# A low-rank operand of the first feed-forward, moved into the last units of the attention before it

## The chip, the cores and the metric

The kernel runs on one core of one Trainium2 chip. The metric is device time in microseconds of one execution; lower is better. The engines are TensorE (PE in the profile, PEld for its weight loads), VectorE (DVE), ScalarE (ACT), GpSimd (POOL) and SyncE (SP), which issues the transfers. Each works through its own instructions in order and waits on semaphores for the others.

## The reference

Two transformer layers over x of shape (2, 512, 512), each an attention and a feed-forward with a layer norm ahead and the input added behind. All is float32. What bears on this change is the first layer's feed-forward, whose three linear maps have a weight that is tiled four times and a low-rank correction of rank 2:

```python
def _qlora_linear(x, wq, A, B):
    w = jnp.tile(wq, (1, 4))
    return x @ w.T + (x @ A.T @ B.T) * 0.5
gate = jax.nn.silu(_qlora_linear(x, w1q, a1, b1))
up = _qlora_linear(x, w3q, a3, b3)
return _qlora_linear(gate * up, w2q, a2, b2)     # hidden width 1376
```

The first layer's attention has 32 heads of width 16 over 8 key heads, with a causal mask.

## The kernel before, in words

The program is four stages in a row: attention 0 (a projection part and an attending part, `attend0`), feed-forward 0 (`feed_forward0`), attention 1, feed-forward 1. Each stage is a block in which every engine has its own list of instructions; a stage begins for an engine when all have ended the one before. Within a stage the order on each engine is written out by hand; there is no planner.

To keep float32 precision on TensorE, every operand is split in a high part (a ScalarE copy that rounds) and a low part (a subtraction of the two, on VectorE or GpSimd), and a product is made of three matmuls: high by high, high by low, low by high.

**`attend0`** runs over eight units u = 0 to 7, a pair of key heads of one sequence each; PAIRS = 4, so u = 4 to 7 are the second sequence. Each loop iteration (L1472 on TensorE, L1688 on VectorE, L1825 on ScalarE) mixes the scores and maxima of unit u with the weighting of unit u - 1. VectorE takes the score maxima (`maxima`, L243 and L1600), GpSimd splits them in two parts for the next product (`put_maxima`, L1909 and L1911), VectorE's maximum two tiles on waits for that; ScalarE makes exponentials (L1783) and their high halves (L1792), GpSimd the low halves (L1938), twenty in a unit. In u = 5 and 6 the first sequence's output projection is laid in between. The rotated keys of a token tile lie in pieces of tensors that the feed-forward uses later: tile 3 of the first sequence in the second half of `f_lo`. TensorE last reads them when it turns the keys of unit 3 (L1350).

**`feed_forward0`** exploits the tiling of the weight: the normalised input, turned so that its 512 columns lie on the partitions, is summed over its four quarters by eight matmuls with an identity (`make_fold`, L2290), then split into `f_hi` (ScalarE, L2046) and `f_lo` (VectorE, L2187). There are two sequences, b = 0 and 1, and twelve tiles of 128 hidden columns each. A tile is a gate product and an up product (`up_base`, L2270 to L2272) with their low-rank terms (`up_lora`, L2314), a silu on ScalarE (L2057), the product on VectorE (`multiply`, L2204, from the one up bank, which TensorE may fill again only then), its split (L2063, L2208), and the down products with the second low-rank operand (`lora_down`, L2330 and L2334).

The low-rank terms need two small operands spread over the partitions. `a_st` (128 x 512) holds the four rows of a1 and a3 in four groups: a clear (L2219), a copy that repeats `a_raw` into all groups (L2072), and a subtraction that makes the last group the low part (L2222). `down_rank` (L2280 to L2282) multiplies it with the normalised input; from the result VectorE picks the rows of a1 and of a3 (`t_stack`, L2177 and L2181), and `up_lora` waits for them. `a2_st` (128 x 1536) is the same for a2: a clear (L2224), a ScalarE copy (L2081), a GpSimd subtraction (L2147), first needed by `lora_down(0)`. The trace leaves digits out of names and so shows both as `f_a_st`; the number of elements tells them apart.

While tiles 0 to 3 of the first sequence run, the normalised rows of the second are made beside them (VectorE L140, TensorE L186, ScalarE L170, VectorE L153), GpSimd sums products by quarters (`add_quarter`, L2134 and L2137) and makes the low parts of the weights for the later tiles (`weights_low`, L2123), which the fifth tile waits for.

The stage's lists before the loop are: ScalarE: copy of `a_st`, square root, `f_hi`. VectorE: clear and subtraction of `a_st`, variances, clear of `a2_st`, `f_lo`, `t_stack(0)`. TensorE: `make_fold(0)`, `down_rank(0)` after a wait for `a_st`, `up_base` of the first gate and up.

Of the kernel before, what the change touches and what calls it, by code (L numbers as in the profile page):

```python
# [13 lines left out]
F32 = mybir.dt.float32  # L14
F32R = mybir.dt.float32r
BF16 = mybir.dt.bfloat16
ALU = mybir.AluOpType
ACT = mybir.ActivationFunctionType
AX_X = mybir.AxisListType.X

P = 128
B, T, D = 2, 512, 512
KT = D // P
# [7 lines left out]
R = 2  # L31
# [1211 lines left out]
def attend0(nc, m, inp):  # L1243

    NU = B * NG // 2
    PAIRS = NG // 2
# [21 lines left out]
    with ExitStack() as ctx:  # L1268
# [17 lines left out]
        late_summed, late_hi_done, late_ready = (sem(n) for n in ("late_summed", "late_hi_done", "late_ready"))  # L1286
        next_ln = LayerNorm(nc, m, ctx, "n1a", None, count=QT, ring=1, turns=[None])
# [291 lines left out]
        def _(dve):  # L1579
# [102 lines left out]
            nc.vector.memset(k_rows[0:64, 0, 1, :].bitcast(F32), 0.0).then_inc(zeroed, 1)  # L1682
            def late_low():

                dve.wait_ge(late_hi_done, 1)
                query_low(nc, m, NT - 1, m.late_a).then_inc(late_ready, 1)

            for u in range(-1, NU + 1):  # L1688
                first = 2 * (u - PAIRS - 1) if u in (PAIRS + 1, PAIRS + 2) else None
                tail = u == NU  # L1690
                maxima(u, 1, 0, 1)
# [73 lines left out]
        def _(act):  # L1765
# [58 lines left out]

            for u in range(-1, NU + 1):  # L1825
                first = 2 * (u - PAIRS - 1) if u in (PAIRS + 1, PAIRS + 2) else None
                ahead = 2 * (u - PAIRS) if u in (PAIRS, PAIRS + 1) else None
# [136 lines left out]

def feed_forward0(nc, m, inp, ahead):

    NR = FQP // P
    GROUPS = 4
# [7 lines left out]
    with ExitStack() as ctx:  # L1976
# [6 lines left out]
        a_st = sb("a_st", [P, KT, P], F32R)  # L1983
# [16 lines left out]
        cleared, a_hi_done, a_ready, loaded_a2, loaded_d = (sem(n) for n in (  # L2000
            "cleared", "a_hi_done", "a_ready", "loaded_a2", "loaded_d"))
# [12 lines left out]

        def group(x, g, n):

            return x[:, :, 32 * g:32 * g + n]

        def all_groups(x, n):

            return x.rearrange("p k (g n) -> p k g n", g=GROUPS)[:, :, :, 0:n]

        def repeated(x):

            return x.unsqueeze(2).to_broadcast([P, x.shape[1], GROUPS, x.shape[2]])

# [12 lines left out]
        def _(act):  # L2039
# [4 lines left out]
            def f_high(b):  # L2044
                act.wait_ge(f_made, b + 1)
                nc.scalar.activation(m.f_hi[:, b * T:(b + 1) * T], fold(b)[:, :], ACT.Copy).then_inc(f_hi_done, 1)  # L2046
# [24 lines left out]
            act.wait_ge(cleared, 1)  # L2071
            nc.scalar.activation(all_groups(a_st[:, :, :], 2 * R), repeated(m.a_raw[:, :, :]), ACT.Copy).then_inc(a_hi_done, 1)  # L2072
            ln.roots(act)
            f_high(0)
            for b in range(B):
                for n in range(NM):
                    silu(b, n)
                    if b == 0 and n == 0:
                        act.wait_ge(loaded_a2, 16)
                        act.wait_ge(cleared, 2)  # L2080
                        nc.scalar.activation(all_groups(a2_st[:, :, :], R), repeated(a2_raw[:, :, :]),  # L2081
                                             ACT.Copy).then_inc(a2_hi_done, 1)
# [89 lines left out]
        def _(dve):  # L2172
# [46 lines left out]
            nc.vector.memset(a_st[:, :, :].bitcast(F32), 0.0).then_inc(cleared, 1)  # L2219
            dve.wait_ge(a_hi_done, 1)  # L2220
            at = group(a_st, GROUPS - 1, 2 * R)
            nc.vector.tensor_tensor(at, m.a_raw[:, :, :], at.bitcast(F32), ALU.subtract).then_inc(a_ready, 1)  # L2222
            ln.variances(dve)
            nc.vector.memset(a2_st[:, :, :].bitcast(F32), 0.0).then_inc(cleared, 1)  # L2224
            f_low(0)
            t_stack(0)
            for b in range(B):
                for n in range(NM):
# [7 lines left out]
                    if b == 0 and n < QT:  # L2236
                        ln.rows(dve, n)
                    if b == 0 and n == QT + 1:
                        t_stack(1)
# [28 lines left out]
        def _(pe):  # L2268
# [90 lines left out]
            pe.wait_ge(a_ready, 1)  # L2359
# [3 lines left out]
            for b in range(B):  # L2363
                for n in range(NM):
                    k = NM * b + n
# [203 lines left out]
def program(nc, inp, out, phases=("attn0", "ffn0", "attn1", "ffn1")):  # L2569

    with ExitStack() as ctx:
# [28 lines left out]
        m.a_raw, m.pick = fsb("a_raw", [P, KT, 2 * R]), fsb("pick", [P, 2])  # L2600

# [164 lines left out]
```

## Time and profile before

| | |
|---|---|
| time, median of 3 runs | 1386.53 us (1384.92 to 1388.66) |
| the profiled execution | 1384.06 us, of which the span from the first to the last instruction is 1382.3 |
| mean granted TensorE clock, as a share of full | 0.996 |
| TensorE busy | 1335.8 us, 97% of the span |
| its weight loads | 1067.4 us, 77% |
| VectorE | 1004.6 us, 73% |
| ScalarE | 716.5 us, 52% |
| GpSimd | 699.4 us, 51% |

The numbers count from the span's start. Attention 0's attending part ends and feed-forward 0 begins near 325.5 us. Busy shares are means over stages with different limits, so what an edit is worth is read from the timeline around it. In a timeline an operation that is held by another engine's use of a shared resource shows as a longer operation, and a wait for a semaphore as idle time ahead of it, in brackets with the instruction that ended it.

### The profile page before, as it was taken

To read this page: it belongs to the slowest core of one execution; us is meant where nothing else is said; L and a number is where in the kernel's file an instruction comes from. 1 tells how busy PE (TensorE), PEld (TensorE's weight loads), DVE (VectorE), ACT (ScalarE), POOL (GpSimd) and SP (SyncE) were. 2 spreads that over 40 slices of the span, in tenths; PEclk is the share of its full clock that TensorE was granted. 3 is DMA by queue.
4 is the path that set the end of the run, shared out by engine and by line. 5 is a ranking of instruction groups with operands and counts; after the bars stand their busy time and mean duration, and the time that the engine had idled before them with its cause. 6 is when DMAs were issued, how large, how long until landed. Compare 5 with 4: busy or idle time off the path is not lost. (4 is left out here: it accounts for less than half of the span.)

```text
span 1382.3 us, 20259 instructions
## 1 busy us (share of the span) xinstructions
PE 1335.8 (97%) x6731; PEld 1067.4 (77%) x6731; DVE 1004.6 (73%) x2372; ACT 716.5 (52%) x1560; POOL 699.4 (51%) x619
## 2 busy tenths in 40 slices
PE   8899999988998999999999999999999999799999
PEld 5666667755776788888888888888888888688887
DVE  8888888867677877787778777877877788622422
ACT  3488887775443644454545444544455446333332
POOL 5689997873545433542444334424434441154552
PEclk9999999999999999999999999999999999999999
DMA  4000000101102110110111101101001010133332
GB/s 144 1 1 1 2 1 2 32 16 54 39 1 76 32 38 9 39 39 16 31 32 31 39 8 32 46 16 32 31 27 36 9 46 0 47 101 92 92 99 79
DMA packets 64950, 50.72 MB, mean 37 GB/s; under 512 B 5776, under 2 KB 54288, under 8 KB 64592
## 3 DMA queue, kind: packets, MB, share of 16 engines
q1 hardware_dynamic: 64848, 49.43, 12.4%
q8 instruction: 55, 0.90, 0.3%
q14 instruction: 47, 0.39, 0.1%
HBM read 47.32 MB, written 2.10 MB: 36 GB/s over the span
## 5 line engine op out<-in xcount | busy, mean ns | idle before, releaser
L1938 POOL TENSOR_TENSOR a_p_lo<-a_prob,a_p_hi 128x512 fp32r<-128x512 f32 x160 | 203.0, 1295 | 22.8 <-ACT a_p_hi L1792 21.9
L243 DVE CUSTOM_DVE_ANT_0 a_score<-a_score,mask_w 128x384 f32<-128x384 f32 (+3 forms) x384 | 196.4, 557 | 9.5 <-PE a_score L1386 4.7
L737 ACT ACTIVATE a_pt_hi<-a_ring 128x512 fp32r<-128x512 f32 x160 | 93.9, 596 | 163.2 <-PE a_ring L421 163.2
L890 POOL TENSOR_TENSOR a_rot_a<-a_rot_a,a_rot_b 128x512 f32<-128x512 f32 x79 | 102.5, 1297 | 147.7 <-DVE a_rot_b L599 147.7
L728 ACT ACTIVATE a_prob<-a_score,a_nmax 128x128 f32<-128x128 f32 (+3 forms) x256 | 132.0, 529 | 57.9 <-DVE a_nmax L243 57.8
L364 PE MATMUL a_xo<-h_hi,w_both 128*128 128x512 f32 x384 | 151.3, 394 | 2.6 <-PEq L1976 2.5
L366 PE MATMUL a_xo<-h_hi,w_both 128*128 128x512 f32 x384 | 150.8, 393 | 0.0
L365 PE MATMUL a_xo<-h_lo,w_both 128*128 128x512 f32 x384 | 150.1, 391 | 0.0
L2565 POOL TENSOR_TENSOR w_both<-raw,w_both 128x512 fp32r<-128x512 f32 (+2 forms) x63 | 87.0, 1407 | 116.0 <-ACT w_both L2509 115.9
L895 POOL TENSOR_TENSOR a_p_lo<-a_rot_a,a_p_hi 128x512 fp32r<-128x512 f32 x79 | 102.1, 1293 | 65.7 <-ACT a_p_hi L754 65.7
L579 DVE TENSOR_TENSOR a_pt_lo<-a_ring,a_pt_hi 128x512 fp32r<-128x512 f32 x160 | 108.5, 686 | 32.1 <-ACT a_pt_hi L737 31.2
L573 DVE TENSOR_SCALAR a_prob<-a_prob,a_rinv 128x128 f32<-128x128 f32 (+3 forms) x256 | 107.8, 463 | 4.8
L1792 ACT ACTIVATE a_p_hi<-a_prob 128x512 fp32r<-128x512 f32 x160 | 99.1, 630 | 18.9 <-PE a_cbank L1424 16.9
L364 PE MATMUL a_xo<-a_wo_hi,a_c_hi 128*128 128x512 f32 x256 | 102.7, 401 | 1.4 <-DVE a_c_lo L584 1.4
L754 ACT ACTIVATE a_p_hi<-a_rot_a 128x512 fp32r<-128x512 f32 x79 | 49.7, 630 | 104.5 <-POOL a_rot_a L890 104.5
L905 POOL TENSOR_TENSOR a_wo_lo<-raw,a_wo_hi 128x512 fp32r<-128x512 f32 x32 | 42.7, 1346 | 116.6 <-ACT a_wo_hi L779 116.6
L900 POOL TENSOR_TENSOR w_both<-raw,w_both 128x512 fp32r<-128x512 f32 x44 | 57.9, 1315 | 86.2 <-ACT w_both L765 86.2
L366 PE MATMUL a_xo<-a_wo_hi,a_c_lo 128*128 128x512 f32 x256 | 100.4, 392 | 0.0
L365 PE MATMUL a_xo<-a_wo_lo,a_c_hi 128*128 128x512 f32 x256 | 100.0, 390 | 0.0
L1783 ACT ACTIVATE a_prob<-a_turned 128x512 f32<-128x512 f32 x160 | 91.7, 588 | 9.5 <-PE a_turned L1408 4.6
L421 PE MATMUL a_ring<-ident,a_prob 128*128 128x128 f32 x640 | 93.6, 272 | 0.7 <-DVE a_pt_lo L579 0.5
L421 PEld LDWEIGHTS a_ring<-ident,a_prob 128*128 128x128 f32 x640 | 77.8, 140 | 17.9 <-DVE a_pt_lo L579 0.7
(380 smaller groups left out, 3644.3 us busy)
## 6 DMA issues: line engine op xcount, KB each, us to landing
raw<-in_L_gate_up_t SPq DMA_DIRECT2D x40, 256.0 KB, 3.1
raw<-in_L_attn_wq SPq DMA_DIRECT2D x32, 256.0 KB, 2.8
raw<-in_L_attn_wo SPq DMA_DIRECT2D x32, 256.0 KB, 2.6
raw<-in_L_down_t SPq DMA_DIRECT2D x20, 256.0 KB, 2.6
raw<-in_L_attn_wk SPq DMA_DIRECT2D x8, 256.0 KB, 2.9
raw<-in_L_attn_wv SPq DMA_DIRECT2D x8, 256.0 KB, 2.9
out<-x SPq DMA_DIRECT2D x8, 256.0 KB, 2.4
x<-in_L_attn_x SPq DMA_DIRECT2D x3, 512.0 KB, 7.8
```

The source lines that it names most:

```text
L243: return nc.vector.tensor_tensor_reduce(scores, scores, m.mask_w[:, T - n:T], -1.0, LARGE, ALU.add, ALU.min, to)
L364: nc.tensor.matmul(out, l_hi, r_hi, start=start, stop=False)
L365: nc.tensor.matmul(out, l_hi, r_lo, start=False, stop=False)
L366: return nc.tensor.matmul(out, l_lo, r_hi, start=False, stop=stop)
L421: last = nc.tensor.transpose(ring[n % 2][:, h * P:(h + 1) * P], prob[i % 2][:, h, j * P:(j + 1) * P], m.ident[:, :])
L573: last = nc.vector.tensor_scalar(pr, pr, rinv[:, i % 2, h:h + 1], None, ALU.mult)
L579: nc.vector.tensor_tensor(pt_lo[:, n % NPT, :], ring[n % 2][:, :], pt_hi[:, n % NPT, :].bitcast(F32), ALU.subtract).then_inc(ring_read, 1)
L728: nc.scalar.activation(prob[i % 2][:, h, 0:n], score[e % NS][:, (h % per) * n:(h % per + 1) * n], ACT.Exp, bias=nmax[:, i % 2, h:h + 1], s ...
L890: nc.gpsimd.tensor_tensor(of_a, of_a, of_b, ALU.add).then_inc(summed, 1)
L895: nc.gpsimd.tensor_tensor(p_lo[:, u % 2, c, :], products(u, c)[0], p_hi[:, u % 2, c, :].bitcast(F32), ALU.subtract).then_inc(p_ready, 1)
L1792: nc.scalar.activation(p_hi[:, mm % NP, :], prob[:, mm % NE, :], ACT.Copy).then_inc(p_hi_done, 1)
L1938: nc.gpsimd.tensor_tensor(p_lo[:, mm % NP, :], prob[:, mm % NE, :], p_hi[:, mm % NP, :].bitcast(F32), ALU.subtract).then_inc(p_ready, 1)
```

## The change

`a_st` is no tensor of its own any more. It is the second half of `f_lo`, which the attention's keys have left by unit 4 and which the feed-forward fills only after the last product with `a_st`. Its three steps go into `attend0`: the clear on VectorE at the head of iteration u = 4, the copy on ScalarE at the head of u = 5, the subtraction on VectorE at the head of u = 6, each with its wait. In `feed_forward0` they are gone, with TensorE's wait for them. ScalarE's `f_hi` goes ahead of the square root. VectorE's clear of `a2_st` goes from ahead of `f_lo` to tile 0 of the loop, behind the first normalised row; ScalarE's copy of a2 goes from behind the silu of tile 0 to behind that of tile 1.

```diff
 # attend0, VectorE
+            def low_rank_down_low():
+                dve.wait_ge(a_hi_done, 1)
+                at = group(m.a_st, GROUPS - 1, 2 * R)
+                nc.vector.tensor_tensor(at, m.a_raw[:, :, :], at.bitcast(F32), ALU.subtract).then_inc(a_ready, 1)
...
             for u in range(-1, NU + 1):
+                if u == PAIRS:
+                    dve.wait_ge(keys_turned, PAIRS)
+                    nc.vector.memset(m.a_st[:, :, :].bitcast(F32), 0.0).then_inc(a_cleared, 1)
+                if u == PAIRS + 2:
+                    low_rank_down_low()
                 maxima(u, 1, 0, 1)
 # attend0, ScalarE
+            def low_rank_down_high():
+                act.wait_ge(a_cleared, 1)
+                act.wait_ge(m.a_loaded, 32)
+                nc.scalar.activation(all_groups(m.a_st[:, :, :], 2 * R), repeated(m.a_raw[:, :, :]), ACT.Copy).then_inc(a_hi_done, 1)
...
+                if u == PAIRS + 1:
+                    low_rank_down_high()
                 high(u - 1, 3, 1, 3)
 # feed_forward0
-        a_st = sb("a_st", [P, KT, P], F32R)
+        a_st = m.a_st
 # feed_forward0, ScalarE
-            act.wait_ge(cleared, 1)
-            nc.scalar.activation(all_groups(a_st[:, :, :], 2 * R), repeated(m.a_raw[:, :, :]), ACT.Copy).then_inc(a_hi_done, 1)
+            f_high(0)
             ln.roots(act)
-            f_high(0)
             for b in range(B):
                 for n in range(NM):
                     silu(b, n)
-                    if b == 0 and n == 0:
+                    if b == 0 and n == 1:
                         act.wait_ge(loaded_a2, 16)
-                        act.wait_ge(cleared, 2)
+                        act.wait_ge(cleared, 1)
                         nc.scalar.activation(all_groups(a2_st[:, :, :], R), repeated(a2_raw[:, :, :]),
                                              ACT.Copy).then_inc(a2_hi_done, 1)
 # feed_forward0, VectorE
-            nc.vector.memset(a_st[:, :, :].bitcast(F32), 0.0).then_inc(cleared, 1)
-            dve.wait_ge(a_hi_done, 1)
-            at = group(a_st, GROUPS - 1, 2 * R)
-            nc.vector.tensor_tensor(at, m.a_raw[:, :, :], at.bitcast(F32), ALU.subtract).then_inc(a_ready, 1)
             ln.variances(dve)
-            nc.vector.memset(a2_st[:, :, :].bitcast(F32), 0.0).then_inc(cleared, 1)
             f_low(0)
             t_stack(0)
...
                     if b == 0 and n < QT:
                         ln.rows(dve, n)
+                    if b == 0 and n == 0:
+                        nc.vector.memset(a2_st[:, :, :].bitcast(F32), 0.0).then_inc(cleared, 1)
 # feed_forward0, TensorE
             make_fold(0)
-            pe.wait_ge(a_ready, 1)
             down_rank(0)
 # program
+        m.a_st = m.f_lo[:, T:2 * T].rearrange("p (k n) -> p k n", k=KT)
```

## Rows read from the trace of the kernel before

**Rows 1.** Stretches: us, busy PE PEld DVE ACT POOL (instructions), clock, DMA, GB/s.

```profile
164.00:191.00 27.00, 26.85 (x151) 18.44 (x150) 22.87 (x64) 23.60 (x45) 26.32 (x28) 1.00 0.00 1
...
191.00:218.00 27.00, 26.75 (x146) 18.48 (x145) 20.42 (x52) 21.02 (x40) 22.09 (x24) 1.00 0.01 2
...
333.80:345.20 11.40, 10.12 (x47) 7.22 (x47) 10.38 (x19) 8.15 (x15) 7.72 (x5) 1.00 0.01 3
```

**Rows 2.** Timeline at the border: start, us, engine, line, operation, count [idle before <- releaser].

```profile
325.73 0.48 DVE L2219 MEMSET f_a_st<- 128x512 f32 x1 [0.46 <-PEq L1268]
...
326.25 0.26 ACT L2072 ACTIVATE f_a_st<-a_raw 128x64 fp32r<-128x64 f32 x1 [6.60 <-DVE f_a_st L2219]
...
326.54 0.18 DVE L2222 TENSOR_TENSOR f_a_st<-a_raw,f_a_st 128x16 fp32r<-128x16 f32 x1 [0.32 <-ACT f_a_st L2072]
...
327.59 1.34 DVE L2224 MEMSET f_a_st<- 128x1536 f32 x1 [0.39 <-DVE n_ve L102]
...
328.85 0.63 DVE L2187 TENSOR_TENSOR f_lo<-f_out,f_hi 128x512 fp32r<-128x512 f32 x1
...
329.53 0.19 PEld L2270 LDWEIGHTS f_gbank<-f_hi,w_both 128*128 128x128 f32 x1 [0.46 <-DVE f_lo L2187]
...
329.55 1.41 DVE L2177 TENSOR_SCALAR f_t_st<-f_tbank,pick 128x512 fp32r<-128x512 f32 x2
...
331.79 0.19 PEld L2314 LDWEIGHTS f_gbank<-f_t_st,b_st 128*128 128x128 f32 x1 [0.35 <-DVE f_t_st L2181]
```

**Rows 3.** Timeline of the stage before: a clear beside GpSimd.

```profile
52.50 1.29 POOL L1240 TENSOR_TENSOR wo_lo<-raw_wo,wo_hi 128x512 fp32r<-128x512 f32 x1
...
53.00 0.48 DVE L1157 MEMSET raw<- 128x512 f32 x1
```

**Rows 4.** Timeline of VectorE and GpSimd at the start of unit 4.

```profile
173.75 1.87 DVE L1600 TENSOR_REDUCE a_nmax<-a_score 128x2 f32<-128x512 f32 x3
...
175.69 0.20 POOL L1909 CAST w_both<-a_nmax 128x8 fp32r<-128x8 f32 x1
...
179.14 0.68 DVE L1623 CAST a_q_max<-a_qkbank 128x512 fp32r<-128x512 f32 x1
```

**Rows 5.** Timeline of GpSimd and VectorE at the start of unit 6.

```profile
233.34 3.78 POOL L1938 TENSOR_TENSOR a_p_lo<-a_prob,a_p_hi 128x512 fp32r<-128x512 f32 x3
...
235.19 1.87 DVE L1600 TENSOR_REDUCE a_nmax<-a_score 128x2 f32<-128x512 f32 x3
...
237.12 0.20 POOL L1909 CAST w_both<-a_nmax 128x8 fp32r<-128x8 f32 x1
...
238.07 0.57 DVE L243 CUSTOM_DVE_ANT_0 a_score<-a_score,mask_w 128x384 f32<-128x384 f32 x1 [1.01 <-PE a_score L1386]
```

**Rows 6.** Timeline: a four-element VectorE operation beside GpSimd.

```profile
279.06 1.29 POOL L1938 TENSOR_TENSOR a_p_lo<-a_prob,a_p_hi 128x512 fp32r<-128x512 f32 x1
...
279.15 1.20 DVE L111 TENSOR_TENSOR n1a_y<-n1a_y 128x4 f32<-128x4 f32 x1
```

**Rows 7.** Timeline of the feed-forward's first tiles.

```profile
333.78 0.63 ACT L2063 ACTIVATE f_p_hi<-f_prod 128x512 fp32r<-128x512 f32 x1
...
335.13 0.68 DVE L2204 TENSOR_TENSOR f_prod<-f_act_g,f_ubank 128x512 f32<-128x512 f32 x1
...
336.75 0.39 PE L2270 MATMUL f_ubank<-f_hi,w_both 128*128 128x512 f32 x1
...
337.66 0.39 PE L2330 MATMUL f_tbank<-f_p_hi,f_a_st 128*128 128x512 f32 x1
...
338.70 1.30 POOL L2137 TENSOR_TENSOR f_quarters<-f_quarters,f_prod 128x512 f32<-128x512 f32 x1 [1.13 <-DVE f_prod L2204]
...
339.14 1.41 DVE L2208 TENSOR_TENSOR f_p_lo<-f_prod,f_p_hi 128x512 fp32r<-128x512 f32 x1 [0.52 <-ACT f_p_hi L2063]
...
339.95 3.16 POOL L2123 TENSOR_TENSOR w_both<-raw,w_both 128x512 fp32r<-128x512 f32 x2
...
343.45 0.39 PE L2270 MATMUL f_ubank<-f_hi,w_both 128*128 128x512 f32 x1
```

More of the change, by code:

```diff
@@ L1286, in attend0 @@
         late_summed, late_hi_done, late_ready = (sem(n) for n in ("late_summed", "late_hi_done", "late_ready"))
+        a_cleared, a_hi_done, a_ready = (sem(n) for n in ("a_cleared", "a_hi_done", "a_ready"))
         next_ln = LayerNorm(nc, m, ctx, "n1a", None, count=QT, ring=1, turns=[None])
@@ L1962, in load_gate_up_part, with group, all_groups, repeated @@
     sp.dma_start(gate_up_raw(m, n), gate_up_part(src, n)).then_inc(loaded, 16)
+GROUPS = 4
+def group(x, g, n):
+    return x[:, :, 32 * g:32 * g + n]
+def all_groups(x, n):
+    return x.rearrange("p k (g n) -> p k g n", g=GROUPS)[:, :, :, 0:n]
+def repeated(x):
+    return x.unsqueeze(2).to_broadcast([P, x.shape[1], GROUPS, x.shape[2]])
 def feed_forward0(nc, m, inp, ahead):
     NR = FQP // P
-    GROUPS = 4
     LOW = slice(32, 64)
@@ L1998, in feed_forward0 @@
         FIRST = 8
-        cleared, a_hi_done, a_ready, loaded_a2, loaded_d = (sem(n) for n in (
-            "cleared", "a_hi_done", "a_ready", "loaded_a2", "loaded_d"))
+        cleared, loaded_a2, loaded_d = (sem(n) for n in ("cleared", "loaded_a2", "loaded_d"))
         w_loaded = m.w_loaded + [sem(f"w_loaded{n}") for n in range(EARLY, PARTS)]
@@ L2013, in feed_forward0 @@
         block = ctx.enter_context(nc.Block())
[L2015 to L2025, printed above, removed]
         @block.sync
```

## The prediction

> **What bounds the kernel now.** I read the share of busy time by engine first: TensorE leads and its granted clock stays at the upper of its two levels (2.4 GHz) in the stretches used here, so a microsecond counts only where it makes TensorE wait. I then read the table of stretches for the places that the change touches. Around the first attention's unit u = 4 TensorE and GpSimd are both busy for over 97% of the 27 us, VectorE 22.87 us; one unit later GpSimd has 5 us to spare and ScalarE 6 us [rows 1]. In the first tiles of the feed-forward VectorE is the busy one, 10.38 of 11.40 us, and TensorE has 10.12 us [rows 1]. Last I read the timeline of the border between the two stages and of the first tiles after it, looking at which instruction waits for which.
>
> At the border the reader is to see two chains. The down operand's chain is the clear (0.48 us), ScalarE's copy (0.26) and the subtraction (0.18), over at 326.72, while TensorE still makes the folded sum: nobody waits for its end. The second operand's clear (1.34) runs at 327.59 and keeps VectorE until 328.85, where the low part of the folded input starts; TensorE's first up projection has its weight load held for 0.46 us by that [rows 2]. But the first gate result is not set by the projection: it needs the rank's picked rows, which VectorE makes from 329.55 on, when TensorE's down products end, and TensorE waits 0.35 us for them at 331.79 [rows 2].
>
> **The change part by part.** Durations are of the profiled execution: 1384.06 us, a span of 1382.3 and 1.8 around it. It lies 2.5 us under the median of the timed runs, 1386.53.
>
> *Removed at the border.* The clear, copy and subtraction leave (0.92 us), the second clear moves away (1.34), and the folded input's high half goes ahead of the square root. The low half can start about half a microsecond earlier and the 0.46 us of waiting goes. What is late next is the pair of products that pick the rank's rows: they start when the down products end, at 329.55, and those follow the folded sum on TensorE without a gap, moved by nothing here. The projections that start sooner end in a longer wait at 331.79. I take 0; the bounds are −0.46 (all of the wait is won) and 0.
>
> *Clear in the attention (u = 4).* The nearest row for this shape is the old clear, 0.48 us. Four clears of 128x512 in the stage before ran beside GpSimd at the same 0.48; one lies wholly inside a 1.29 us subtraction [rows 3], so I add no contention. It goes ahead of the three reductions at 173.75 that end at 175.62. GpSimd's split of these maxima started at 175.69, right behind, and VectorE's next maximum waits for that split, so the whole queue behind moves by 0.48 us until VectorE's next pause [rows 4]. In it stands the copy at 179.14 that empties the query bank [rows 4], and TensorE's next transposes and the score bank behind them have only some tenths to spare. I take +0.3 of the 0.48, more than half because both engines are full; the bounds are 0 and +0.5 (GpSimd, held by the same 0.48, has no idle time to give).
>
> *Copy in the attention (u = 5).* One ScalarE copy, 0.26 us [rows 2], in a stretch where ScalarE is busy 21.02 of 27 us and GpSimd has slack [rows 1]. I take 0; without that cover it costs 0.26. Its waits (the clear, an early load) were met a unit earlier, so nothing queues behind them.
>
> *Subtraction in the attention (u = 6).* Alone it took 0.18 us [rows 2]. It now stands at 235.19, ahead of three reductions, and GpSimd is inside a row of three subtractions, 233.34 to 237.12, one per 1.26 us [rows 5]. A VectorE operation on 4 elements a partition with both inputs in SBUF took 1.20 us when it met such a subtraction, and ended with it, at 280.35 [rows 6]. So mine would wait for the one that ends at 235.86: 0.7 us instead of 0.18, at most 0.18 + 1.26 = 1.44. The reductions end 0.7 later, GpSimd's split moves from 237.12 to 237.8, and the maximum at 238.07, which had a pause of 1.01 us ahead of it, starts at about 238.35. I take +0.3; the bounds are 0 and +0.9.
> The Trainium skill says in "SBUF — State Buffer", section "Who interferes with whom", that a VectorE instruction with two SBUF inputs and a GpSimd instruction that reads SBUF exclude each other for a whole instruction, whichever issued first. The 1.20 us agrees; by a clear reading of 0.18 without that rule this term would be 0.
>
> *The second clear in its new place.* It stands behind the first normalised row and ahead of the second product, at 335.13. The old one held VectorE for 1.26 us until the next start [rows 2]. So the second product moves from 335.13 to 336.4 and ends at 337.07. Two things follow.
> First, TensorE's next up projection, at 336.75 [rows 7], needs that product: +0.37 for it.
> Second, ScalarE. Its copy of the second operand now sits behind the second gate and waits for the clear until 336.4. Queued behind it are the first product's high half, before at 333.78 [rows 7], now at 336.75 to 337.4, and the next normalised tile's high half. Meanwhile GpSimd gets the product it was waiting for at 337.1 and starts its sum of 1.30 us, so the low half of the first product meets it: that pairing stretched a low half to 1.41 us in the old run, where an operation of its shape took 0.68 [rows 7]. It would end near 339.0. The down product that TensorE did at 337.66 [rows 7] then comes at 339.05, +1.4. Behind it on VectorE stand a tile's low half, the next normalised row and the third product, three operations of the second product's kind (0.68 each, some 0.55 from start to start, as an estimate): the third product ends near 340.65.
> GpSimd waits for it: its next sum goes from 338.70 to 340.7, and the two weight subtractions behind it (3.16 us) from 339.95 to 342.3; they end near 345.4. TensorE needs the second of them at 343.45 [rows 7], which gives +2.0 by this path as well. Some comes back: VectorE had a pause of 0.52 us ahead of 339.14 and lost 0.7 us to the meeting there, and both are in the way of the late chain no more. I take +1.6. The bounds are +0.4 (only the direct wait) and +2.3 (all of GpSimd's lateness). Behind these tiles TensorE runs without such pauses, so the shift stays.
> The Trainium skill, "VectorE: DVE Perf Modes", section "Zero memsets can be issued as uint32 (trn2)", counts one cycle per element; at the 0.96 GHz of its specifications 1536 elements are 1.60 us, an estimate. The row says 1.34, and that is used; by the page the sum would be 0.26 higher.
>
> *Sum.* 0 + 0.3 + 0 + 0.3 + 1.6 = +2.2 us; outer bounds −0.46 + 0 + 0 + 0 + 0.4 = −0.1 and 0 + 0.5 + 0.26 + 0.9 + 2.3 = +4.0. On the profiled execution that is 1386.3, on the median 1386.53 + 2.2 = 1388.7.
>
> **The rivals.**
> A, no net effect: the moved clear falls into time that VectorE would have spent waiting for TensorE, so only the direct 0.37 is paid and the border gives it back: 1386.5. For it: VectorE does pause in these tiles. Against: the pause is 0.52 us, the clear holds 1.26, and it holds ScalarE too.
> B, faster: the border decides. If the first gate is set by the projection and not by the picked rows, the 0.46 us is won; if the stage's first tiles hide the clear, it is kept: 1386.53 − 0.46 = 1386.1, and with the old chain's 0.92 us as well, if the block's beginning moves with it, 1385.2. It decides from the point where the picked rows start before TensorE's down products end. Against: they start right behind them now.
> C, worse: both attention terms and the lateness of the weight subtractions are paid in full, +4.0: 1390.5. It decides where GpSimd has no idle time left between 175 and 195 and between 338 and 346. For it: 97% busy in the first. Against: five idle microseconds in the unit that follows.
> D, the clear of the attention does not land before it is read or a wait of it stalls a queue: the waits' events lie one unit or more ahead, so I give it next to nothing.
>
> **How the numbers follow.** The forecast gets 0.58, A 0.15, B 0.11, C 0.14, D and the unforeseen 0.02. The range runs from B's deeper end to a little beyond C, 1385.2 to 1391.2, since a median of few runs moves by about a microsecond too (the shown runs go from 1384.92 to 1388.66). About 0.3% (4.16 us) is what a measurement of this kernel can tell from no change: the sum is half of that. Faster by more, under 1382.4, has no case here: 0.03. Slower by more, over 1390.7, is C with a push: 0.10. Within: 0.87.
>
> **What would show it.** Right: the picked rows start no earlier against TensorE's first product of the stage than now, while the wait for the low half is gone; the first product's high half begins about 3 us later against the stage's start than before, and its low half is stretched beyond 1 us; TensorE waits near the third and fourth tile for rows or for weights, and the fifth tile's up projections come 1.5 to 2 us later; in the attention the moved subtraction takes well over 0.18 us and unit 6's score waits grow by some tenths. Wrong: if the first product's low half comes on time, the ScalarE queue argument fails; if the fifth tile is late by under 0.5 us, A or B holds; if the attention's length up to the border grows by over 1 us, C does.

## The result, and the profile after

The changed kernel takes 1388.28 us (median of 22 runs, 1387.13 to 1389.81), the kernel before 1385.53 (22 runs on the same chip, 1384.58 to 1388.66). The ratio is 1.0017 with a 95% interval of 1.0011 to 1.0023: slower by 2.4 us (1.5 to 3.2) by the ratio, by 2.75 by the medians. 1388.7 was predicted, +2.2 on the 1386.53 that three runs had given; what is compared is the difference.

Two stretches are compared from here on, each between two rows of one trace, so that where a stage begins does not matter. Each figure is of one record; records whose stretch holds the same instructions agree within 0.1 us in the table below (27.52 to 27.59 and 27.71 to 27.73 in unit 4, 28.15 to 28.19 and 30.48 to 30.55 in the feed-forward). "Attention" runs from the key copy of unit 1 to TensorE's first product of the folded sum (240.53 us before), and within it "unit 4" from one unit's key copy to the next (27.53 before). "Fold to seventh product" runs from that first product of the fold to VectorE's product of tile 6. The two ends of it, first in the kernel before:

```profile
325.59 1.15 PE L2290 MATMUL f_out<-h_hi,ident_r 128*128 128x512 f32 x4 [1.78 <-PEq L1268]
...
353.74 0.69 DVE L2204 TENSOR_TENSOR f_prod<-f_act_g,f_ubank 128x512 f32<-128x512 f32 x1 [0.88 <-ACT f_act_g L2057]
```

and in the changed one:

```profile
324.93 1.17 PE L2309 MATMUL f_out<-h_hi,ident_r 128*128 128x512 f32 x4 [1.78 <-PEq L1268]
...
355.41 0.69 DVE L2226 TENSOR_TENSOR f_prod<-f_act_g,f_ubank 128x512 f32<-128x512 f32 x1 [0.89 <-ACT f_act_g L2081]
```

That is 28.15 us before and 30.48 after: +2.33, and the later tiles keep it (to the 24th product 87.27 and 89.62). The attention grew from 240.53 to 240.83, of which 0.20 is in unit 4. Together +2.63, which is the measured difference within its interval. The profiled executions differ by more, 3.4 us of span (1382.3 and 1385.7): -0.96 in the first 58 us, +0.30 and +2.36 up to attention 1's first product, +0.99 behind it and +0.73 near 1165. In the first stretch no edited instruction lies, and what brings its difference is open; the last two are not shown to be the change's, and come back below.

The border after the change, the answer to [rows 2]:

```profile
327.04 0.60 ACT L2070 ACTIVATE f_hi<-f_out 128x512 fp32r<-128x512 f32 x1 [8.05 <-PE f_out L2309]
...
327.74 0.69 DVE L2209 TENSOR_TENSOR f_lo<-f_out,f_hi 128x512 fp32r<-128x512 f32 x1 [1.91 <-ACT f_hi L2070]
...
328.89 1.41 DVE L2199 TENSOR_SCALAR f_t_st<-f_tbank,pick 128x512 fp32r<-128x512 f32 x2 [0.46 <-PE f_tbank L2301]
...
331.13 0.19 PEld L2333 LDWEIGHTS f_gbank<-f_t_st,b_st 128*128 128x128 f32 x1 [0.66 <-DVE f_t_st L2203]
```

The picked rows start 3.96 us after the fold, as before, released by TensorE's down products. The low half comes earlier and nobody gains by it: the wait for the rows is 0.66 instead of 0.35.

VectorE's next maximum in unit 4 and TensorE's wait 17 us later, before:

```profile
176.19 0.57 DVE L243 CUSTOM_DVE_ANT_0 a_score<-a_score,mask_w 128x384 f32<-128x384 f32 x1 [0.56 <-POOL w_both L1911]
...
193.43 0.49 PE L1408 MATMUL a_turned<-a_q_max,a_k_rows 128*128 128x512 f32 x1 [0.24 <-ACT a_prob L1783]
```

VectorE and GpSimd at the start of unit 4 [rows 4] and of unit 6 [rows 5], after:

```profile
172.99 0.48 DVE L1700 MEMSET f_lo<- 128x512 f32 x1
173.40 1.81 DVE L1601 TENSOR_REDUCE a_nmax<-a_score 128x2 f32<-128x512 f32 x3
...
175.28 0.20 POOL L1929 CAST w_both<-a_nmax 128x8 fp32r<-128x8 f32 x1 [0.54 <-DVE a_nmax L1601]
175.30 0.57 DVE L243 CUSTOM_DVE_ANT_0 a_score<-a_score,mask_w 128x384 f32<-128x384 f32 x1
...
192.73 0.51 PE L1409 MATMUL a_turned<-a_q_max,a_k_rows 128*128 128x512 f32 x1 [0.42 <-ACT a_prob L1795]
...
234.49 0.72 DVE L1688 TENSOR_TENSOR f_lo<-a_raw,f_lo 128x16 fp32r<-128x16 f32 x1
235.13 1.87 DVE L1601 TENSOR_REDUCE a_nmax<-a_score 128x2 f32<-128x512 f32 x3
...
237.07 0.20 POOL L1929 CAST w_both<-a_nmax 128x8 fp32r<-128x8 f32 x1 [0.65 <-DVE a_nmax L1601]
...
237.38 0.57 DVE L243 CUSTOM_DVE_ANT_0 a_score<-a_score,mask_w 128x384 f32<-128x384 f32 x1 [0.37 <-POOL w_both L1929]
```

The reader is to see where each lateness stops. In unit 4 VectorE's next maximum starts at 175.30, right behind the reductions and beside GpSimd's split: it doesn't wait for that split. It starts 9.09 us behind the unit's key copy, as before, so its pause of 0.56 us took the clear's 0.48. GpSimd does wait, 0.54 us, in a unit where it paused for no more than 0.20 and 0.33 us before (at 185.69 and 193.97), and 17 us later TensorE waits 0.42 us for an exponential, where it waited 0.24. In unit 6 the maximum keeps a pause of 0.37 of its 1.01 us [rows 5] and starts 9.56 us behind the key copy, as before.

The first tiles after, the answer to [rows 7] (all engines, in order of time):

```profile
334.82 1.34 DVE L2256 MEMSET f_a_st<- 128x1536 f32 x1 [0.27 <-issue]
336.08 0.63 DVE L2226 TENSOR_TENSOR f_prod<-f_act_g,f_ubank 128x512 f32<-128x512 f32 x1
336.26 0.29 ACT L2103 ACTIVATE f_a_st<-f_a_raw 128x96 fp32r<-128x96 f32 x1 [3.09 <-DVE f_a_st L2256]
336.44 0.61 ACT L2087 ACTIVATE f_p_hi<-f_prod 128x512 fp32r<-128x512 f32 x1
...
336.86 1.29 POOL L2156 TENSOR_TENSOR f_quarters<-f_prod 128x512 f32<-128x512 f32 x1
337.09 1.60 DVE L2230 TENSOR_TENSOR f_p_lo<-f_prod,f_p_hi 128x512 fp32r<-128x512 f32 x1 [0.38 <-ACT f_p_hi L2087]
...
338.75 0.50 PE L2349 MATMUL f_tbank<-f_p_hi,f_a_st 128*128 128x512 f32 x1 [0.79 <-DVE f_p_lo L2230]
...
339.67 0.67 DVE L2226 TENSOR_TENSOR f_prod<-f_act_g,f_ubank 128x512 f32<-128x512 f32 x1
339.81 0.66 PE L186 MATMUL f_out<-ident,n_row 128*128 128x128 f32 x4 [0.32 <-DVE n_row L140]
...
342.06 2.71 POOL L2145 TENSOR_TENSOR w_both<-raw,w_both 128x512 fp32r<-128x512 f32 x2
343.61 1.71 DVE L2230 TENSOR_TENSOR f_p_lo<-f_prod,f_p_hi 128x512 fp32r<-128x512 f32 x1 [0.52 <-ACT f_p_hi L2087]
343.68 0.47 PE L2289 MATMUL f_gbank<-f_hi,w_both 128*128 128x512 f32 x1 [0.47 <-POOL w_both L2145]
...
344.92 0.47 PE L2289 MATMUL f_ubank<-f_hi,w_both 128*128 128x512 f32 x1
```

ScalarE's copy sat 3.09 us waiting for the clear, with the first product's high half behind it; the low half then met GpSimd's sum and took 1.60 us; TensorE waits for it, then for a row, then for the weights. The fifth tile's up projection comes 19.99 us after the fold instead of 17.86.

### The profile page after: what moved, and what is told of

Read it like the earlier page. It is cut to its first block and busy times, and to the rows that moved or that the text cites. A ratio compares the mean times of both kernels' runs of the same rounds, so it can differ in the third digit from the quotient of the medians.

```text
span 1385.7 us, 20261 instructions
## 1 busy us (share of the span) xinstructions
PE 1336.5 (96%) x6731; PEld 1067.4 (77%) x6731; DVE 1004.6 (72%) x2372; ACT 716.7 (52%) x1560; POOL 699.6 (50%) x619
```

## The experiments

Spans in us. "Ratio" is time over that of the kernel before, with its 95% interval.

| kernel | unit 4 | attention | fold to 7th product | ratio |
|---|---|---|---|---|
| before | 27.53 | 240.53 | 28.15 | |
| changed | 27.73 | 240.83 | 30.48 | 1.0017 (1.0011 to 1.0023) |
| e1 second clear back at the border | 27.73 | 240.81 | 28.19 | 0.9999 (0.9990 to 1.0008) |
| e2 second clear moved alone | 27.55 | 240.61 | 30.52 | 1.0011 (1.0002 to 1.0020) |
| e3 ScalarE's copy later | 27.73 | 240.77 | 29.67 | 1.0005 (0.9996 to 1.0014) |
| e6 attention's steps doubled | 28.37 | 241.44 | 30.48 | 1.0022 (1.0013 to 1.0030) |
| e9 weights early | 27.73 | 240.81 | 30.99 | 1.0016 (1.0007 to 1.0025) |
| e9 again | 27.71 | 240.81 | 30.61 | 1.0023 (1.0013 to 1.0034) |
| e11 a_st's steps in units 5 to 7 | 27.54 | 240.30 | 30.55 | 1.0013 (1.0004 to 1.0022) |
| e5 a_st's steps in the tail, clear at the border | 27.54 | 241.07 | 28.15 | 1.0002 (0.9993 to 1.0010) |
| e8 = e5 with GpSimd's clear, inverses at the border | 27.59 | 241.08 | 27.96 | 1.0001 (0.9991 to 1.0010) |
| e10 = e8 with weights early | 27.58 | 241.08 | 28.76 | 0.9993 (0.9984 to 1.0001) |
| e12 = e8 with the steps in units 5 to 7 | 27.52 | 240.32 | 29.52 | 1.0002 (0.9994 to 1.0011) |
| e13 = e12 with weights early | 27.53 | 240.35 | 28.76 | 1.0002 (0.9994 to 1.0011) |

**Which part costs.** The changed kernel with the second clear and ScalarE's copy back in their old places (e1), and the kernel before with only these two moved (e2):

```diff
 # e1, against the changed kernel
             ln.variances(dve)
+            nc.vector.memset(a2_st[:, :, :].bitcast(F32), 0.0).then_inc(cleared, 1)
             f_low(0)
...
-                    if b == 0 and n == 0:
-                        nc.vector.memset(a2_st[:, :, :].bitcast(F32), 0.0).then_inc(cleared, 1)
...
-                    if b == 0 and n == 1:
+                    if b == 0 and n == 0:
                         act.wait_ge(loaded_a2, 16)
```

> The changed kernel with the second operand's clear back at the border, right behind the variances, and ScalarE's copy of it back behind the first gate; the attention keeps its three new steps. In the changed kernel VectorE stands idle 1.91 us there before it makes the folded input's low part, so a clear of 1.34 fits. Measure: from TensorE's first product of the feed-forward to the start of the seventh product of gate and up (28.15 us before, 30.48 changed), and from the second unit's key copy to the feed-forward's first product (240.53 before, 240.83 changed). Theory (the new place of the second clear costs 2.3 us, the attention 0.3): 28.0 to 28.3 and 240.8, time 0.9998 to 1.0005 of before. Rival (the attention's steps or the reuse of the tile cost what was lost): 240.8 and 30 or so, time 1.0012 or more.

> The kernel before with only the second operand's clear and its ScalarE copy moved into tiles 0 and 1; the first operand stays at the border. Theory: all of the feed-forward's loss is here, first product to seventh product 30.3 to 30.6 us, attention 240.5, time 1.0012 to 1.0020 of before. Rival: without the moved first operand the clear is hidden by the border's old chain, 28.2 to 29.0, time within 1.0005.

The fold to the seventh product reads 28.19 in e1 and 30.52 in e2: the whole of the feed-forward's loss is the second clear with its copy, and the rest of the change neither adds to it nor takes from it. The border's 0.92 us of a_st work is gone in e1, and its fold to the seventh product is no shorter than in the kernel before: that term is worth nothing.

**ScalarE's queue.** The changed kernel with ScalarE's a2 copy behind the first product's high half and the first tile's high half:

```diff
-                    if b == 0 and n == 1:
-                        act.wait_ge(loaded_a2, 16)
-                        act.wait_ge(cleared, 1)
-                        nc.scalar.activation(all_groups(a2_st[:, :, :], R), repeated(a2_raw[:, :, :]),
-                                             ACT.Copy).then_inc(a2_hi_done, 1)
...
                     if b == 0 and 1 <= n <= QT:
                         ln.high(act, n - 1)
+                    if b == 0 and n == 1:
+                        act.wait_ge(loaded_a2, 16)
+                        act.wait_ge(cleared, 1)
+                        nc.scalar.activation(all_groups(a2_st[:, :, :], R), repeated(a2_raw[:, :, :]),
+                                             ACT.Copy).then_inc(a2_hi_done, 1)
```

> The changed kernel with ScalarE's copy of the second operand put behind the high half of the first product and of the first normalised tile, so that these no longer wait for the clear. Theory (about half of the loss is ScalarE's queue behind the clear, the other half VectorE's own 1.3 us): the first product's high half starts within 1 us of the first silu's end again, its low half no longer meets GpSimd's sum, first product to seventh product 29.1 to 29.6, time 1.0007 to 1.0014 of before. Rival (the clear's time on VectorE is all of it, ScalarE's wait is hidden): 30.3 to 30.5, time as the changed kernel, 1.0015 or more. A second rival (ScalarE's queue is all of it): 28.4 or less.

VectorE and TensorE of that kernel:

```profile
337.20 0.68 DVE L2230 TENSOR_TENSOR f_p_lo<-f_prod,f_p_hi 128x512 fp32r<-128x512 f32 x1
...
338.40 1.12 DVE L140 TENSOR_SCALAR n_row<-x,n_mv,n_rstd 128x512 f32<-128x512 f32 x1
...
339.57 0.66 PE L186 MATMUL f_out<-ident,n_row 128*128 128x128 f32 x4 [0.57 <-DVE n_row L140]
```

The low half is back at 0.68 us and 0.81 of the 2.33 us return, a little under what was expected. The meeting with GpSimd has moved to the next operation, the row, 1.12 us instead of 0.53, and TensorE waits for that one. So 0.8 us is ScalarE's queue with the low half behind it. The 1.5 that is left is put down to VectorE's queue, the clear's length and a little more with the row's meeting in it, because nothing else was moved; no run takes it away alone. (By its ratio e3 can be told neither from the kernel before nor from the changed one; the reading rests on the spans.)

**The attention's steps.** The changed kernel with the clear of u = 4 done twice and a second small operation with two SBUF inputs behind the subtraction of u = 6 (a maximum of values with themselves, which changes nothing):

```diff
+                    dve.wait_ge(a_cleared, 1)
+                    nc.vector.memset(m.a_st[:, :, :].bitcast(F32), 0.0).then_inc(a_cleared, 1)
...
+                same = group(m.a_st, 0, 2 * R)
+                nc.vector.tensor_tensor(same, same.bitcast(F32), same.bitcast(F32), ALU.max).then_inc(a_ready, 1)
```

> The changed kernel with the clear of unit 4 made twice in a row, and behind the subtraction of unit 6 a second VectorE operation of its size with both inputs in SBUF that leaves the values as they are. In the changed kernel the clear cost 0.2 us between two key copies (27.73 against 27.53) and the subtraction, 0.72 us long instead of 0.18, nothing (33.90 against 33.90). Theory (the clear used up the slack of unit 4, the subtraction ate most of a pause of 1.01 us and waits for a whole GpSimd operation): unit 4 takes 0.3 to 0.5 us more than in the changed kernel, the second operation waits for the next GpSimd subtraction, so both together last 1.9 to 2.1 us, and unit 6 takes 0.5 to 1.0 more; time 1.0005 to 1.0012 over the changed kernel, 1.0022 to 1.0030 of before. Rival (both lie in pauses): no more than 0.1 in either unit, time as the changed kernel.

GpSimd in unit 4 and VectorE in unit 6 of that kernel:

```profile
177.79 0.20 POOL L1933 CAST w_both<-a_nmax 128x8 fp32r<-128x8 f32 x1 [1.19 <-DVE a_nmax L1601]
...
236.98 0.72 DVE L1688 TENSOR_TENSOR f_lo<-a_raw,f_lo 128x16 fp32r<-128x16 f32 x1
237.63 0.16 DVE L1690 TENSOR_TENSOR f_lo<-f_lo 128x16 fp32r<-128x16 f32 x1
```

Unit 4 grows by 0.64 over the changed kernel: the second clear's 0.48 and the 0.17 us that it waits for the first come through in full, more than the 0.3 to 0.5 expected, and GpSimd's wait for the maxima goes from 0.54 to 1.19. The first clear had met what slack there was and cost 0.20. In unit 6 the expectation fell: the second operation took 0.16 us, not another whole GpSimd operation, and the unit did not grow.

The next run moves the three steps one unit on each (`PAIRS + 1`, `PAIRS + 2` and `PAIRS + 3` in the three conditions):

> The changed kernel with the three a_st steps one unit later each: clear at the head of u = 5, copy at u = 6, subtraction at u = 7. The a2_st clear stays in tile 0. Theory (the 0.20 us of unit 4 is paid because GpSimd has no idle time there, and an operation moved beside slack on GpSimd costs nothing): unit 4 is back at 27.53 us, unit 5 stays at 33.88, units 6 and 7 within 0.05 of 33.90, the attention within 0.1 of the kernel before (240.53); from the fold to the seventh product still 30.5 us; time 0.2 us under the changed kernel, about 2.4 us over the kernel before. Rival (a clear ahead of the reductions costs its 0.2 in any unit): unit 5 grows by 0.2 or more and the attention stays 0.3 over the kernel before.

```profile
201.31 0.48 DVE L1700 MEMSET f_lo<- 128x512 f32 x1
201.71 1.81 DVE L1601 TENSOR_REDUCE a_nmax<-a_score 128x2 f32<-128x512 f32 x3
...
204.05 0.57 DVE L243 CUSTOM_DVE_ANT_0 a_score<-a_score,mask_w 128x384 f32<-128x384 f32 x1 [0.53 <-PE a_score L1387]
...
205.93 1.29 POOL L1958 TENSOR_TENSOR a_p_lo<-a_prob,a_p_hi 128x512 fp32r<-128x512 f32 x1 [0.60 <-ACT a_p_hi L1804]
```

The same two places in the changed kernel, which has no clear there:

```profile
203.50 0.57 DVE L243 CUSTOM_DVE_ANT_0 a_score<-a_score,mask_w 128x384 f32<-128x384 f32 x1 [1.01 <-PE a_score L1387]
...
205.38 1.29 POOL L1958 TENSOR_TENSOR a_p_lo<-a_prob,a_p_hi 128x512 fp32r<-128x512 f32 x1 [1.08 <-ACT a_p_hi L1804]
```

In unit 5 the same clear falls into a pause of VectorE (1.01 us in the changed kernel, 0.53 left here, ended by TensorE's score) and costs nothing: unit 4 is back at 27.54, unit 5 stays at 33.88. GpSimd is late for the maxima there too, by 0.57 us, but 2 us on it has a pause of 1.08 us for ScalarE's high half, and 0.60 of that is left here: in this unit it has the time to give. That the attention came out 0.2 under the kernel before was not expected; it is a by-product in unit 7 (below). Put into the tail, right ahead of the low half of a context that TensorE waits for (0.33 us there), the clear costs the attention 0.54, all of its 0.48 and a little more, where nothing was expected: that is e5, which is e1 with the clear at the head of u = NU and the copy and the subtraction beside the output stage's own low-rank steps. Its feed-forward reads 28.15, as expected.

> As the first experiment (second clear back at the border), and the first operand's three steps not in units 4 to 6 but in the attention's last iteration, where VectorE pauses up to 4.3 us for TensorE and GpSimd makes no more than ten subtractions. Theory: the attention gives the 0.3 us back, 240.5 from the second key copy to the feed-forward; first product to seventh product 28.1 to 28.2, since the picked rows still start when the down products end; time 0.9995 to 1.0003 of before. Rival (the freed border is worth something once nothing is lost elsewhere): 27.7, time 0.9993 or less.

**Is it GpSimd that is late, or VectorE?** GpSimd's second pair of weight subtractions one tile earlier, in the changed kernel:

```diff
-                    if b == 0 and n == 3:
+                    if b == 0 and n == 2:
                         weights_low(2)
                         weights_low(3)
```

> The changed kernel with GpSimd's subtractions of the third and fourth weight pieces put ahead of its sum of tile 2 instead of behind it. In the changed kernel that sum waits for the late third product and the subtractions start at 342.06, and TensorE's fifth tile waits 0.47 us for them at 343.68. Theory (GpSimd's lateness is the last link of the chain that the prediction names): the fifth tile's first gate product starts about 0.7 us earlier and the second about 1.0, first product to seventh product falls from 30.48 to 29.4 to 29.9, time 1.0005 to 1.0014 of before. Rival (the late rows from VectorE would hold TensorE as long): 30.2 to 30.5, time as the changed kernel.

It read 30.99, no gain, but with a granted clock of 0.58 of full from 341 to 345: the lower level (1.2 GHz) from 341.7 to 345.1. The same kernel once more:

> The changed kernel with GpSimd's second pair of weight subtractions one tile earlier, once more: its first run read 30.99 us from the fold to the seventh product where 29.4 to 29.9 were expected, and its record shows the granted clock at 0.5 from 341.2 to 345.4, right behind two waits of TensorE of 0.79 and 0.76 us. Theory (the clock took the gain): 29.2 to 29.5 us if the clock reads 1.00 from 333 to 350 in this record, 30.9 to 31.1 if it falls again there. Rival (the late rows hold TensorE in any case, the clock only shows it): 30.5 or more at full clock.

The stretches of the first of the two runs (us; busy PE, PEld, DVE, ACT, POOL; granted clock; DMA):

```profile
341.00:345.00 4.00, 3.70 (x12) 3.03 (x13) 3.35 (x5) 1.74 (x4) 3.06 (x2) 0.58 0.00 0
```

and of the second, with one of the moved subtractions, VectorE's row beside it and TensorE's wait for that row:

```profile
341.00:345.00 4.00, 3.83 (x20) 2.90 (x19) 3.87 (x6) 3.35 (x6) 3.04 (x3) 1.00 0.00 0
```

```profile
338.92 2.71 POOL L2145 TENSOR_TENSOR w_both<-raw,w_both 128x512 fp32r<-128x512 f32 x2 [0.48 <-ACT w_both L2066]
339.51 0.97 DVE L140 TENSOR_SCALAR n_row<-x,n_mv,n_rstd 128x512 f32<-128x512 f32 x1
340.54 0.66 PE L186 MATMUL f_out<-ident,n_row 128*128 128x128 f32 x4 [0.76 <-DVE n_row L140]
```

At full clock it reads 30.61, so the clock theory fell and its rival holds: with the weights in time TensorE waits for VectorE's rows instead, 0.76 us for the one that it waited 0.32 for in the changed kernel. But the rows are later by the edit itself: the moved subtractions of GpSimd now run beside VectorE's row, which takes 0.97 us instead of 0.53, and beside the next low half, 1.17 instead of 0.68. What the early weights win, these meetings take back. Whether VectorE's queue would hold TensorE as long without them is not shown.

**Versions that were to win.** e8 is e5 with GpSimd clearing a2_st when the stage starts, the square root ahead of `f_high`, and VectorE's inverses and first normalised row ahead of the loop; e10 adds the early weights, e12 puts the a_st steps into units 5 to 7 instead of the tail, e13 does both.

```diff
 # e8, GpSimd, VectorE and ScalarE at the start of the stage
+            nc.gpsimd.memset(a2_st[:, :, :].bitcast(F32), 0.0).then_inc(cleared, 1)
...
             ln.variances(dve)
-            nc.vector.memset(a2_st[:, :, :].bitcast(F32), 0.0).then_inc(cleared, 1)
+            ln.inverses(dve)
             f_low(0)
             t_stack(0)
+            ln.rows(dve, 0)
...
-                    if b == 0 and n == 0:
-                        ln.inverses(dve)
-                    if b == 0 and n < QT:
+                    if b == 0 and 0 < n < QT:
                         ln.rows(dve, n)
...
-            f_high(0)
             ln.roots(act)
+            f_high(0)
```

> As the kernel with the first operand's steps in the attention's last iteration, but what the change has freed on VectorE at the border is used: GpSimd, idle there, clears the second operand, ScalarE takes the square root ahead of the folded input's high half again, VectorE makes the inverse deviations (five small operations, 0.96 us together) in its pause ahead of the folded input's low half, and the first normalised row right behind the picked rows. They leave tile 0, where VectorE is the engine that sets the pace. Theory (a clear of 1.26 us in tile 0 cost 2.3, so taking 1.4 us out gives 0.5 to 1.5): first product to seventh product 26.7 to 27.7, time 0.9990 to 0.9997 of before, the first version to beat it. Rival (before the change VectorE has just enough slack there): 27.9 to 28.2, time 0.9997 to 1.0003.

> The kernel of the inverses at the border with GpSimd's weight subtractions ahead of its sum of tile 2 as well. Theory: GpSimd's chain is no longer the last link once VectorE is early, so little more is won, 0 to 0.4 us less than without it. Rival: the sum that is put behind holds the product ring and the stage loses up to 1 us.

> The a_st steps as in the run above (u = 5, 6, 7), and the feed-forward's beginning as in the run with the inverses at the border: GpSimd clears a2_st when the stage starts, the square root goes ahead of f_high, VectorE's inverses and first normalised row come before the loop. Theory: the attention takes what it took before (240.5 us, against 241.1 with the clear in the tail), the fold to the seventh product 27.96 us as there (28.15 before); the sum is 0.2 us under the kernel before, ratio 0.9990 to 1.0003, best measured 1385.3 to 1386.1. Rival (the steps cost their time in every place of the attention): attention 240.9 or more, ratio 1.0000 to 1.0008.

> The run with the a_st steps in units 5 to 7 and the inverses at the border, and in it GpSimd's second pair of weight subtractions one tile earlier (weights_low(2) and (3) at n == 2). Two things set its time by the runs so far. Attention: 240.3 us as in that run (240.53 before). Feed-forward, from the fold to the seventh product: the two runs that had these edits and read 28.76 and 29.52 us both show a granted clock of 0.5 (1.2 GHz) for some 3.3 us from 326 on; at full clock the lost 1.6 to 1.7 us come back. Theory: 27.0 to 27.3 us where the clock stays at 1.00 in that stretch, 28.6 to 28.9 where it falls, nothing between; in sum 1.2 us under the kernel before at full clock, 0.4 over it with the fall, ratio between 0.9985 and 1.0000. Rival (the clock is not what made those two stretches longer, the edits are): 28.7 us or more at full clock, ratio 0.9998 or more.

None of them can be told from the kernel before; the best, e10, has 0.9993 with an interval that reaches 1.0001. e8's fold to the seventh product was to be 26.7 to 27.7 and is 27.96, where its rival put it (before the change VectorE has just enough slack there). e10's was to be 0 to 0.4 us shorter than e8's and is 28.76, and e13's is 28.76 too, where its expectation put it for a fall of the clock. e12's was to be 27.96 and is 29.52. Its stretches at the border (columns as above):

```profile
326.00:327.00 1.00, 1.00 (x4) 0.79 (x3) 0.95 (x1) 0.28 (x2) 0.93 (x1) 0.51 0.75 218
327.00:328.00 1.00, 1.00 (x4) 0.81 (x3) 0.61 (x4) 0.23 (x2) 0.00 (x0) 0.50 1.09 305
328.00:329.00 1.00, 1.00 (x4) 0.61 (x2) 0.58 (x3) 0.98 (x2) 0.00 (x0) 0.50 0.91 267
```

and those of e8, whose feed-forward is the same:

```profile
327.00:328.00 1.00, 1.00 (x6) 0.84 (x5) 1.00 (x1) 0.45 (x1) 1.00 (x1) 1.00 0.46 131
328.00:329.00 1.00, 1.00 (x6) 0.76 (x5) 0.59 (x4) 0.81 (x3) 0.12 (x1) 1.00 1.09 314
```

In e12 TensorE runs at the lower of its two levels (1.2 GHz) from 326 to 329.4, four matmuls in a microsecond instead of six. From the fold to the first gate's low-rank term e12 takes 7.78 us and e8 6.20; from there to the seventh product 21.74 and 21.76. So the edit did what was expected and the clock took 1.58. e10 and e13 show the same fall (7.79 us to the gate) and from the gate 20.97: against e12, which has the fall too, early weights gain 0.8 us here, where in e9 they gained nothing. Without the fall e13 would read 28.76 - 1.59 = 27.2, 1.0 under the kernel before; that is an estimate, which takes the tiles to run the same behind a gate that is not late. No record shows it: the clock fell at this border in e10, e12 and e13 and in none of the other records. Nor does a timed run: the fastest of e13's eleven took 1384.80 us, the fastest of the kernel before on the same chip 1384.76 (of 19). From 315 to 325 TensorE was busy for 6.8, 6.5 and 6.5 us in these three and for 6.8, 6.5 and 6.9 in the kernel before, the changed one and e8, so that does not tell them apart. What brings the fall on stays open.

## Why the prediction was right

**Border, 0: right,** and by its reason: the picked rows start 3.96 us after the fold in both kernels, and the won wait turns up as a longer wait for them. e1 shows the same in the fold to the seventh product (28.19 against 28.15).

**Clear in u = 4, +0.3: 0.20,** within its bounds, but by half of the reason. "VectorE's next maximum waits for that split, so the whole queue behind moves" was wrong. In the changed kernel the maximum starts at 175.30, while the split is being made, so it never waited for it; by the pause at the same place of unit 5 (1.01 us, ended by TensorE's score) the release is the score, though the bracket at 176.19 names the split. VectorE made up its 0.48 us in that pause, 0.56 us long before. What was late was GpSimd, and the bound put in a parenthesis, that it "has no idle time to give", carries the price. e6 and e11 bear it out: a second clear comes through in full, and one unit on, where GpSimd has slack, the clear costs nothing.

**Copy in u = 5, 0: right.** Unit 5 is 33.88 us in both.

**Subtraction in u = 6, +0.3: 0.** Its length came as predicted (0.7; 0.72 measured), its price did not: unit 6 is 33.90 in both. The step that failed is the maximum "at about 238.35". The pause ahead of it was TensorE's, as the bracket in [rows 5] says; it was 1.01 us long and took the delay whole, with 0.37 left.

**Second clear, +1.6: +2.33,** past the upper bound by a hair. Every step of the chain came: the high half 3.3 us late against the fold, the low half stretched (1.60), the down product, the third product, GpSimd's sum, the weights. The fifth tile's up projection was put at 345.4 on the clock of before and came at 345.58 (the fold starts 0.66 us earlier in the changed kernel, so 0.66 is added to its times here). The links between came some 0.35 later than written (the second product 336.74 for 336.4, the third one's end 341.00 for 340.65): VectorE stood 0.27 us ahead of the clear, an idle time that the profile puts down to no wait. The weight subtractions, 2.71 us long and not 3.16, gave that back. The step that failed is the last one, "Some comes back: VectorE had a pause of 0.52 us ... and lost 0.7 us to the meeting there, and both are in the way of the late chain no more." From the second low half they are gone, as written (0.68 us, no pause). But VectorE has the pause of 0.52 us again ahead of the third, which meets GpSimd and takes 1.71 us where it took 1.17, and the first one has a meeting of its own. With the 2.0 left as it stood, this term would have been right within 0.35.

**Sum, +2.2:** 0.20 + 0.1 of hundredths elsewhere in the attention + 2.33 = 2.63. The attention's terms were 0.3 too much in sum, the second clear's 0.7 too little: that the sum comes within 0.4 is in part luck, since the two misses have opposite signs. That 1388.7 and 1388.28 lie closer still is luck too: the 1386.53 that the forecast started from lay 1.0 over the median of 22 runs. Rival A (no net effect) and B (the border decides) are ruled out by e2 and e1. C was right in its feed-forward part and wrong in its attention part.

## What to carry to other kernels

A clear moved off a border costs its whole length, and more, if it lands ahead of the engine that the next stage's steady order hangs on: look who stands behind it in every queue that waits for it, here ScalarE's high half for 0.8 us and, by what is left, VectorE's own operations for 1.5. A short operation is free ahead of a pause that another engine's result ends, in a unit where the engines that read its followers have slack as well; a bracket in the timeline names the last event, so check at a second place of the same kind which engine it is. Don't count on a later pause giving something back unless the late chain itself waits in it.

## What the runs showed of the hardware

A meeting between VectorE and GpSimd can end two ways. In attention 1 the same two operations meet in the kernel before

```profile
1163.05 0.75 DVE L573 TENSOR_SCALAR a_prob<-a_prob,a_rinv 128x384 f32<-128x384 f32 x2
...
1163.41 1.54 POOL L928 TENSOR_TENSOR w_both<-raw,w_both 128x512 fp32r<-128x512 f32 x1 [4.51 <-ACT w_both L771]
```

and in the changed one, on the same phase to 0.01 us:

```profile
1165.73 1.88 DVE L573 TENSOR_SCALAR a_prob<-a_prob,a_rinv 128x384 f32<-128x384 f32 x2
...
1166.09 1.30 POOL L928 TENSOR_TENSOR w_both<-raw,w_both 128x512 fp32r<-128x512 f32 x1 [4.51 <-ACT w_both L771]
```

Once GpSimd pays 0.24 us, once VectorE pays 1.13, and 0.7 of that reaches the end of the stage: the +0.73 near 1165. The Trainium skill says in "SBUF — State Buffer", section "Who interferes with whom", that the order of issue decides who blocks and that the other is held for the whole instruction; these rows agree that one of the two is held each time. The order they don't show: the later of VectorE's two operations starts 0.02 us ahead of GpSimd's in both records. The edit does not reach this stage. But all thirteen records other than that of the kernel before show the second form, so the +0.73 belongs to that one record. If the kernel before ran so in every execution, the times would differ by 2.63 + 0.73 = 3.4 us, just outside the interval (1.5 to 3.2).

In e6 the second small operation took 0.16 us right behind the first: there two VectorE operations in a row got through on one wait. e11's gain in unit 7 comes from meetings too: in the norm's chain of four-element operations two are held in the kernel before (0.82 us and the 1.20 of [rows 6]) and one in e11 (1.25); e12 and e13, with the steps in the same units, have the same gain (240.32 and 240.35).

The granted clock falls to its lower level for some 3 to 7 us at several places of each record, and a fall costs by where it lies: 1.58 us at the border, 0.4 in e9's tiles (30.99 against 30.61), and perhaps 1.0 behind attention 1's first product. There the first stretch of attention 1, from its first product to its second output's low half, takes 48.5 to 48.7 us where the fall begins up to 0.5 us behind that product, ahead of it or elsewhere (the kernel before, e2, e3, e5, e8, e9 again, e10 to e13) and 49.5 where it begins 1.1 to 1.5 us behind it (the changed kernel, e1, e9), but 48.75 in e6, where it begins 1.35 us behind. So the +0.99 of the two profiled executions goes with the fall's place in most records, and is not settled.
